# Attention moments: the feature products of two heads in eight made by GpSimd, the other six by VectorE

## The chip, the core and the metric

The kernel runs on one core of a Trainium2 chip. The core has four compute engines with a queue each: TensorE (PE; its weight loads are the rows PEld), VectorE (DVE), ScalarE (ACT) and GpSimd (POOL). SyncE (SP) issues transfers. Each engine takes its instructions in order, and engines wait for one another by semaphores. The metric is the device time of the whole program in microseconds, as the median over several executions.

## The reference, cut to what matters

The program is one layer: a normalization, a graph network over 50000 edges, an attention, and a feed-forward stage with eight experts. The change lies in the attention, which replaces the softmax by a second-order polynomial of the normalized keys k and queries q. What it needs of keys and values are sums over all 3125 rows, called moments here:

```
kn = normalize(k) * scale
kv_mod = einsum('bhni,bhnj,bhne->bhije', kn, kn, vN)   # second moments
kv     = einsum('bhnd,bhne->bhde', kn, vN)             # first moments
vsum   = sum(vN)
y = A * einsum(qn, qn, kv_mod) + scale**2 * einsum(qn, kv) + scale**4 * vsum
```

There are 8 heads of 32 columns. Since kn[i] * kn[j] is symmetric, the kernel forms for each row and head only the 17 cyclic diagonals kn[j] * kn[j + d], d = 0 to 16, each of 32 products: 544 products a head. These are the features.

## The kernel before, in words

The stage is the function mix_moments. Its first part (up to about 112 us) normalizes rows and makes queries. Then the moments run over 25 tiles of 128 rows (the last has 64), unrolled in the program, each engine with its own list:

- TensorE, for tile i: project(i + 2) makes keys and values of the tile after next into one of two banks pkv (L447, L448). Then, once feat of tile i has come, the 16 matmuls of tile i (L510, L513), four for each pair of heads, add features times values into the banks pm. The last signals mm.
- ScalarE: spread(i + 1) squares the keys of the next tile and copies its values (L550, L555). Then copies(i): the first 16 columns of each head are repeated behind the 32 (L572, signal wrap), so that a cyclic shift is a plain slice, and the keys are copied into the feature tile (L575, signal linear). Then scale(i + 1), a square root (L564).
- VectorE: squares(i + 1) sums the squares of a head (L699), features(i, 0) and features(i, 2) are two products (L728), inverse(i + 1) is a maximum and a reciprocal on 8 columns (L705, L706), features(i, 4), extend(i + 1) writes the normalized keys of the next tile into ext (L714), and features(i, 6) signals feat.
- GpSimd clears the buffer shared (L436) before the first tile and then has nothing to do until the stage is over.

One features call covers two heads: a tensor_tensor of 128 partitions by 1088 products. Both inputs are slices of the same tile ext in SBUF, the first read 17 times over, the second shifted by one column for each diagonal. The tiles ext and F (the features) have two buffers each. So features(i, 0) waits for wrap of tile i and for mm of tile i - 2, and extend waits for the features of the tile two back. There is no planner here; each engine's order is that of the loops.

After the last mm, VectorE (L769) and ScalarE (L621) copy the sums out of the banks, and the function mix_answers, then the graph network and the experts follow.

Of the kernel before, what the change touches and what calls it, by code (L numbers as in the profile page):

```python
# [10 lines left out]
ALU = mybir.AluOpType  # L11
ACT = mybir.ActivationFunctionType
AX = mybir.AxisListType

N, C, E = 3125, 256, 50000
STEPS, TYPES = 3, 3
# [11 lines left out]
NODST = 4000  # L28
EROWS = E // P
EREST = E - EROWS * P  # L30
EB = 4
# [13 lines left out]
HEADS, HD = 8, 32  # L45
ND = HD // 2 + 1
# [125 lines left out]
def mix_moments(nc, A, acc, xnT, ident, ones, q_cols, K, edges, rows_to, cols_to):  # L172

    with ExitStack() as ctx:
        sem = scoped(nc, ctx)

        def sb(name, shape, dt=F32):
            return ctx.enter_context(nc.sbuf_tensor(f"mk_{name}", shape, dt))
# [7 lines left out]
        KTILES = (NP + P - 1) // P  # L186
# [3 lines left out]
        def kt(i):  # L190
            return min(P, NP - i * P)
# [9 lines left out]
        factor = sb("factor", [P, KC, PLACES])  # L201
# [8 lines left out]
        sq = [sb(f"sq{b}", [P, C]) for b in range(2)]  # L210
        ss = [sb(f"ss{b}", [P, 3, HEADS]) for b in range(2)]
        ext = [sb(f"ext{b}", [P, HEADS, HD + HD // 2]) for b in range(2)]
        room = sb("F", [P, 2 * HEADS * NW])
        F = [room[:, b * HEADS * NW:(b + 1) * HEADS * NW].rearrange("p (h f) -> p h f", h=HEADS) for b in range(2)]
        vf = [sb(f"vf{b}", [P, HEADS, VD]) for b in range(3)]
        sums = shared[:, :].rearrange("p (m f h) -> p m f h", m=KC, h=QUAD)
# [16 lines left out]
        ptt = ps("ptt", [P, 2, KC, PT])  # L233
        pkv = [ps(f"pkv{b}", [P, 2 * C]) for b in range(2)]
        S = {n: sem(f"mk_{n}") for n in ("in", "w_in", "bq2", "zero", "mask", "wq", "set", "biased", "bq_in", "bq_sum", "bq", "q_sum", "q_out", "q_norm", "q_root", "q_dve", "q_spread", "q_new",
                                         "kv", "sq", "v", "ss", "root", "small", "ext", "wrap", "linear", "feat", "mm", "sums", "turned", "factor", "out")}
        n_z, n_x, n_t, n_c, n_o, n_g, n_l, n_b, n_v, n_s, n_r = (sem(f"norm_{n}") for n in (
            "zeroed", "rows", "turned", "copied", "stored", "high", "low", "stats", "var", "std", "inverse"))
        x_in = [sem(f"norm_x_in{g}") for g in range(GROUPS)]
# [11 lines left out]
        def place(j):  # L251

            return pm[j // 15][:, j % 15 * VD:(j % 15 + 1) * VD]

        def load_edges(e, k, name):
# [4 lines left out]
            e.dma_start(ei[0:n, k, 3, :], a[3 * P * P:EROWS * P].rearrange("(r q) -> r q", q=P)).then_inc(e_in, 16)  # L260
            e.dma_start(ei[n:n + 1, k, 3, 0:EREST], a[EROWS * P:E].rearrange("(r q) -> r q", r=1)).then_inc(e_in, 16)

# [75 lines left out]
        def dve_moments(e, g):  # L338
            e.wait_ge(x_in[g], 16 if g < GROUPS - 1 else 32)
            for i in range(4 * g, 4 * g + 4):  # L340
                e.bn_stats(stats[:, i, :], acc[:, i, :]).then_inc(n_b, 1)
            e.wait_ge(n_b, 8 * g + 4)
            for i in range(4 * g, 4 * g + 4):
                e.bn_aggr(mv[:, i, :], stats[:, i, :]).then_inc(n_b, 1)
            e.wait_ge(n_b, 8 * g + 8)
            e.tensor_scalar(rstd[:, 4 * g:4 * g + 4], mv[:, 4 * g:4 * g + 4, 1], 1e-5, None, ALU.add).then_inc(n_v, 1)
# [38 lines left out]
        def pe_turn(e, j):  # L385
# [5 lines left out]
                    mm = e.transpose(ptt[:, t, k, :], xr[(2 * j + t) % 4][:, k * P:(k + 1) * P], ident[0:PT, 0:PT])  # L391
            mm.then_inc(n_t, 1)

        with nc.Block() as block:
            @block.sync
            def _(e):
# [24 lines left out]
            @block.gpsimd  # L421
            def _(e):
                e.memset(anti[:, :], 0.0).then_inc(e_io, 1)
                e.wait_ge(e_io, 1)
                e.affine_select(out=anti[:, :], in_=anti[:, :], compare_op=ALU.not_equal, fill=1.0,
                                base=1 - P, pattern=[[1, P]], channel_multiplier=1).then_inc(e_io, 1)
                e.memset(mask[:, :], 1.0 / N).then_inc(S["zero"], 1)
                e.wait_ge(S["zero"], 1)

                e.affine_select(out=mask[:, :], in_=mask[:, :], compare_op=ALU.is_ge, fill=0.0, base=KLAST - 1,  # L430
                                pattern=[[0, 1]], channel_multiplier=-1).then_inc(S["mask"], 1)
                e.memset(ends[:, :], 0.0).then_inc(S["zero"], 1)
                for b in range(2):
                    e.wait_ge(q_stored[b], 32 * KC * ((GROUPS + 1 - b) // 2))
                e.wait_ge(S["q_norm"], GROUPS)
                e.memset(shared[:, :], 0.0).then_inc(S["zero"], 1)  # L436

            @block.tensor
            def _(e):
                def project(i):  # L440
                    n = kt(i)
                    if i >= 2:
                        e.wait_ge(S["sq"], i - 1)
                        e.wait_ge(S["v"], i - 1)
                        e.wait_ge(S["ext"], i - 1)
                    for k in range(KC):
                        e.matmul(pkv[i % 2][0:n, :], xnT[:, k, i * P:i * P + n], w[:, k, C:3 * C], start=(k == 0), stop=False)  # L447
                    e.matmul(pkv[i % 2][0:n, :], ones3[:, 0:n], bias3[:, 0:2 * C], start=False, stop=True).then_inc(S["kv"], 1)  # L448
# [51 lines left out]
                for i in range(KTILES):  # L500
                    n = kt(i)
                    if i + 2 < KTILES:
                        project(i + 2)
                    e.wait_ge(S["v"], i + 1)
                    e.wait_ge(S["linear"], i + 1)
                    e.wait_ge(S["feat"], i + 1)
                    for h in range(0, HEADS, 2):
                        o = h // 2 * TAIL
                        for d in range(2):
                            e.matmul(pm[h // 2][64 * d:64 * d + VD, 0:CUT], vf[i % 3][0:n, h + d, :], F[i % 2][0:n, h + d, 0:CUT],  # L510
                                     start=(i == 0), stop=(i == KTILES - 1), skip_group_check=True)
                        for d in range(2):
                            mm = e.matmul(pm[4][64 * d:64 * d + VD, o:o + TAIL], vf[i % 3][0:n, h + d, :], F[i % 2][0:n, h + d, CUT:NW],  # L513
                                          start=(i == 0 and h == 0), stop=(i == KTILES - 1), skip_group_check=True)
                    mm.then_inc(S["mm"], 1)

                e.wait_ge(S["sums"], 12)
                for j in range(KC * PLACES):
                    o = diagonal(j) * HD
                    mm = e.matmul(place(j), sums[0:ROWS, j // PLACES, o:o + HD, :].rearrange("p i h -> p (i h)"), unit[0:ROWS, :], start=(j % 15 == 0), stop=True, skip_group_check=True)  # L520
# [111 lines left out]
            def _(e):  # L632
# [75 lines left out]
                def extend(i):  # L708
                    n = kt(i)
                    if i >= 2:  # L710
                        e.wait_ge(S["feat"], i - 1)
                        e.wait_ge(S["linear"], i - 1)
                    e.wait_ge(S["kv"], i + 1)
                    e.tensor_tensor(ext[i % 2][0:n, :, 0:HD], pkv[i % 2][0:n, 0:C].rearrange("p (h d) -> p h d", h=HEADS),  # L714
                                    ss[i % 2][0:n, 2, :].unsqueeze(2).to_broadcast([n, HEADS, HD]), ALU.mult).then_inc(S["ext"], 1)

                def features(i, h):

                    n = kt(i)
                    x = ext[i % 2]  # L720
                    a = x[0:n, :, :].ap
                    E = HD + HD // 2
                    turned = bass.AP(x[0:n, :, :].tensor, x[0:n, h:h + 1, :].offset, [list(a[0]), [E, 2], [1, ND], [1, HD]])
                    if h == 0:
                        e.wait_ge(S["wrap"], i + 1)
                        if i >= 2:
                            e.wait_ge(S["mm"], i - 1)
                    ins = e.tensor_tensor(F[i % 2][0:n, h:h + 2, 0:ND * HD].rearrange("p h (d j) -> p h d j", d=ND),  # L728
                                          x[0:n, h:h + 2, 0:HD].unsqueeze(2).to_broadcast([n, 2, ND, HD]), turned, ALU.mult)
                    if h == HEADS - 2:  # L730
                        ins.then_inc(S["feat"], 1)
                dve_moments(e, 0)
                dve_moments(e, 1)
                dve_tiles(e, 0)
# [17 lines left out]
                squares(0)  # L752
                inverse(0)
                extend(0)
                for i in range(KTILES):
                    if i + 1 < KTILES:
                        squares(i + 1)
                    features(i, 0)
                    features(i, 2)
                    if i + 1 < KTILES:  # L760
                        inverse(i + 1)
                    features(i, 4)
                    if i + 1 < KTILES:
                        extend(i + 1)
                    features(i, 6)
                e.wait_ge(S["mm"], KTILES)
                e.wait_ge(S["zero"], 3)
                for t in range(HEADS // 2):
# [9 lines left out]
                for m in range(3):  # L778
                    a, b = 15 * m, min(15 * m + 15, KC * PLACES)
# [1175 lines left out]
```

## Time and profile before

| | us |
|---|---|
| median of 3 runs | 3060.28 (3055.79 to 3067.04) |
| the profiled execution: its own time | 3079.78 |
| its span in the profile | 3078.1 |
| TensorE busy in the span | 2647.3 (86%) |
| VectorE busy | 1593.7 (52%) |
| GpSimd busy | 1334.5 (43%) |
| the moments, from the first features to the last matmul of the last tile | 120.75 to 288.09 |

The profiled execution took 19.5 us more than the median. Times in the trace are counted from the span's start. A row of the timeline that ends in x2 or more merges instructions of one kind that follow each other on the engine; the value in square brackets is the idle time ahead of it and what ended it.

### The profile page before, as it was taken

Reading aid. Unit: us, or ns where it says so; the run is one execution under the profiler, and the core shown is the slowest. Engines: PE = TensorE matmul, PEld = TensorE weight load, DVE = VectorE, ACT = ScalarE, POOL = GpSimd, SP = SyncE. Lnnn points to the kernel's source line nnn. Section 1 sums busy time; section 2 is a strip of 40 time slices with the busy share of each in tenths; the row PEclk is TensorE's granted clock in tenths of the full one; section 3 lists DMA queues with packets and bytes.
Section 4 is the critical chain, followed back from the end, with each engine's and each line's share of the span. In section 5 each row is a group of like instructions: output and inputs, shape, how many; then the busy total and the mean of one; then the engine's idle time right before and its main releaser. Section 6 shows DMA issues by size and latency. Waiting matters only on the chain. (4 is left out here: it accounts for less than half of the span.)

```text
span 3078.1 us, 39296 instructions
## 1 busy us (share of the span) xinstructions
PE 2647.3 (86%) x13041; PEld 1704.6 (55%) x13041; DVE 1593.7 (52%) x3119; ACT 642.6 (21%) x1180; POOL 1334.5 (43%) x1375
## 2 busy tenths in 40 slices
PE   5898899669988989688999897798898875899997
PEld 3434455355555556454555555654445455788886
DVE  6798877335555555254555552466667684111110
ACT  3211100111111114111111114122212231333222
POOL 0000000356666661666666643666666600333433
PEclk8898999879999999799999998899999995999998
DMA  4300765434444442444444434433444413133223
GB/s 128 130 1 1 263 238 192 152 91 131 142 143 130 143 125 86 142 127 128 128 142 144 130 105 139 131 114 113 128 129 122 122 50 113 32 89 90 65 63 71
DMA packets 201473, 362.85 MB, mean 118 GB/s; under 512 B 27937, under 2 KB 156109, under 8 KB 201104
## 3 DMA queue, kind: packets, MB, share of 16 engines
q0 software_dynamic: 67776, 169.95, 20.1%
q1 hardware_dynamic: 129564, 186.48, 18.1%
q10 hardware_dynamic: 3956, 4.19, 0.5%
q8 instruction: 95, 1.56, 0.2%
q14 instruction: 82, 0.67, 0.1%
HBM read 293.37 MB, written 70.34 MB: 118 GB/s over the span
## 5 line engine op out<-in xcount | busy, mean ns | idle before, releaser
L1443 POOL DMA_INDIRECT g_ring<-h_rows,idx x780 | 768.2, 985 | 400.9 <-issue 199.3
L1114 PE MATMUL g_pagg<-g_onehot,g_ring 128*128 128x144 f16 x4704 | 425.7, 231 | 196.5 <-issue 187.8
L1114 PEld LDWEIGHTS g_pagg<-g_onehot,g_ring 128*128 128x128 f16 x4704 | 343.3, 100 | 452.7 <-issue 433.6
L1285 DVE TENSOR_TENSOR g_agg<-g_agg,g_pagg 128x288 f32 x585 | 265.4, 454 | 402.0 <-remote 233.1
L1443 POOL DMA_INDIRECT g_ring<-xn_rows,idx x390 | 386.6, 991 | 197.7 <-issue 102.3
L1288 DVE SCALAR_TENSOR_TENSOR g_onehot<-iota_keys,shift,keys 128x288 f16<-128x288 f16 x585 | 299.6, 513 | 0.6 <-issue 0.6
L1191 PE MATMUL g_pr<-g_agg,g_wc 128*128 128x448 f32 (+1 forms) x576 | 231.5, 524 | 15.2 <-issue 9.5
L1377 DVE SCALAR_TENSOR_TENSOR g_t<-g_ph,g_bh,g_rT 128x448 f32<-128x448 f32 (+1 forms) x144 | 89.9, 624 | 290.4 <-remote 209.2
L1191 PE MATMUL g_pz<-g_agg,g_wc 128*128 128x448 f32 (+1 forms) x576 | 230.8, 523 | 1.8 <-issue 1.7
L1191 PE MATMUL g_pr<-g_hT,g_wh 128*128 128x448 f32 (+1 forms) x576 | 226.0, 513 | 6.4 <-issue 6.3
L1191 PE MATMUL g_pz<-g_hT,g_wh 128*128 128x448 f32 (+1 forms) x576 | 221.6, 505 | 9.3 <-issue 6.3
L1191 PE MATMUL g_ph<-g_hT,g_wh 128*128 128x448 f32 (+1 forms) x576 | 224.0, 512 | 2.6 <-issue 2.5
L1191 PE MATMUL g_pi<-g_agg,g_wc 128*128 128x448 f32 (+1 forms) x576 | 222.8, 509 | 2.6 <-issue 2.5
L1239 ACT ACTIVATE g_nT<-g_t,g_bi 128x448 f32<-128x448 f32 (+1 forms) x144 | 89.7, 623 | 646.6 <-DVE g_t L1384 401.8
L1921 DVE TENSOR_TENSOR f_ys<-f_bank,f_b 128x256 f32<-128x256 f32 x58 | 24.6, 425 | 381.1 <-PE f_bank L1870 319.5
L1870 PE MATMUL f_bank<-f_w,f_hid 128*128 128x256 f32 x928 | 207.9, 382 | 6.0 <-ACT f_hid L1892 6.0
L1862 PE MATMUL f_bank<-f_slotsT,f_w 128*128 x928 | 207.7, 382 | 1.0 <-ACT f_slotsT L1885 1.0
L1436 POOL DMA_INDIRECT g_ring<-xn_rows,g_pre_idx x2 | 2.1, 1074 | 465.3 <-DVE g_pre_idx L1264 465.0
L1870 PEld LDWEIGHTS f_bank<-f_w,f_hid 128*128 128x128 f32 x928 | 173.9, 190 | 35.2 <-issue 12.7
L1862 PEld LDWEIGHTS f_bank<-f_slotsT,f_w 128*128 128x128 f32 x928 | 178.1, 192 | 26.0 <-issue 1.4
L1235 ACT ACTIVATE g_rT<-g_pr,g_brz 128x448 f32<-128x448 f32 (+1 forms) x144 | 84.5, 587 | 416.2 <-remote 281.8
L1892 ACT ACTIVATE f_hid<-f_bank,f_b 128x256 f32<-128x256 f32 x232 | 108.9, 474 | 247.0 <-PE f_bank L1862 246.8
(353 smaller groups left out, 3409.2 us busy)
## 6 DMA issues: line engine op xcount, KB each, us to landing
ma_R<-q_cols SPq DMA_DIRECT2D x27, 896.0 KB, 9.8
f_w<-in_L_ffn_W SPq DMA_DIRECT2D x16, 1024.0 KB, 7.7
h_cols<-g_hn SPq DMA_DIRECT2D x36, 448.0 KB
h_rows<-g_rows SPq DMA_DIRECT2D x36, 448.0 KB
g_hT<-h_cols SPq DMA_DIRECT2D x36, 448.0 KB
mix_R<-q_cols SPq DMA_DIRECT2D x15, 896.0 KB, 10.0
g_ring<-h_rows,idx POOLq DMA_INDIRECT x780
ma_R<-q_cols SPq DMA_DIRECT2D x9, 1120.0 KB, 5.6
```

What stands on the lines that cost most here:

```text
L1114: mm = e.matmul(pg[:, k * TYPES:(k + 1) * TYPES, :].rearrange("p t d -> p (t d)"), ring[:, slab, c, o:o + P], hot[:, c, :], start=(c == 0 ...
L1191: mm = e.matmul(p[:, 0:W], w, x, start=(first and k == 0), stop=(final and k == KC - 1), skip_group_check=True)
L1235: e.activation(rT[:, 0:W], pr[:, 0:W], ACT.Sigmoid, bias=brz[:, t, m:m + 1]).then_inc(S["r"], 1)
L1239: e.activation(nT[:, 0:W], t1[:, 0:W], ACT.Tanh, bias=bi[:, t, 4 + m:5 + m]).then_inc(S["n"], 1)
L1285: e.tensor_tensor(agg[:, :, bass.ds(o, DT)], agg[:, :, bass.ds(o, DT)], pagg[b % BANKS][:, :, :], ALU.add).then_inc(S["added"], 1)
L1288: e.scalar_tensor_tensor(out=onehot[:, b % 4, :, :], in0=iota_keys[:, :].unsqueeze(1).to_broadcast([P, BATCH, NKEY]), scalar=shift[:, 0:1] ...
L1377: e.scalar_tensor_tensor(out=t1[:, 0:W], in0=ph[:, 0:W], scalar=bh[:, t, 4 + m:5 + m], in1=rT[:, 0:W], op0=ALU.add, op1=ALU.mult).then_inc ...
L1443: e.indirect_dma_start(ring[:, b % SLABS, c, :], None, tables[s], bass.IndirectOffsetOnAxis(ap=idx[:, o:o + 1], axis=0)).then_inc(landed[b ...
L1862: mm = e.matmul(p1[m % 4], w1[:, x % 2, k, m * P:(m + 1) * P], slotsT[:, k, bass.ds(t * ST, ST)], start=(k == 0), stop=(k == KC - 1))
L1870: mm = e.matmul(p2[c], hid[:, m, c * P:(c + 1) * P], w2[:, x % 2, m, :], start=(m == 0), stop=(m == HC - 1))
L1892: e.activation(hid[:, m, :], p1[m % 4], ACT.Gelu, bias=b1[:, x, m:m + 1]).then_inc(S["hidden"], 1)
L1921: e.tensor_tensor(ys[:, c, :], p2[c], b2[:, x, :], ALU.add).then_inc(S["plain"], 1)
```

## The change

The function features moves out of VectorE's block, gets the engine as an argument, and is called by two engines. VectorE makes heads 0 to 5 of each tile and signals feat with features(i, 4). GpSimd, behind its clearing of shared, makes heads 6 and 7 of all 25 tiles and signals a new semaphore, feat_last. The features instruction itself is the same on both engines. Both wait for wrap of the tile and mm of the tile two back. TensorE waits for feat before the first pair of heads, as before, and for feat_last before the last pair. extend waits for both signals of the tile two back, since both engines read ext. The pieces of the diff below are, in order, the function, GpSimd's list, TensorE's, extend, and VectorE's loop over tiles.

```diff
+        def features(e, i, h):
+            n = kt(i)
+            x = ext[i % 2]
...
+            if h in (0, HEADS - 2):
+                e.wait_ge(S["wrap"], i + 1)
+                if i >= 2:
+                    e.wait_ge(S["mm"], i - 1)
+            return e.tensor_tensor(F[i % 2][0:n, h:h + 2, 0:ND * HD].rearrange("p h (d j) -> p h d j", d=ND),
+                                  x[0:n, h:h + 2, 0:HD].unsqueeze(2).to_broadcast([n, 2, ND, HD]), turned, ALU.mult)
...
@@ -434,6 +448,8 @@
                 e.memset(shared[:, :], 0.0).then_inc(S["zero"], 1)
+                for i in range(KTILES):
+                    features(e, i, HEADS - 2).then_inc(S["feat_last"], 1)
@@ -505,6 +521,8 @@
                     for h in range(0, HEADS, 2):
+                        if h == HEADS - 2:
+                            e.wait_ge(S["feat_last"], i + 1)
@@ -709,26 +727,12 @@
                     if i >= 2:
                         e.wait_ge(S["feat"], i - 1)
+                        e.wait_ge(S["feat_last"], i - 1)
@@ -755,14 +759,13 @@
                         squares(i + 1)
-                    features(i, 0)
-                    features(i, 2)
+                    features(e, i, 0)
+                    features(e, i, 2)
                     if i + 1 < KTILES:
                         inverse(i + 1)
-                    features(i, 4)
+                    features(e, i, 4).then_inc(S["feat"], 1)
                     if i + 1 < KTILES:
                         extend(i + 1)
-                    features(i, 6)
```

VectorE's list for one tile in the middle of the loop, before: mk_ss are the sums of squares, mk_ext the normalized keys, mk_F the features, and L728 the four products.

```order
L699 TENSOR_REDUCE mk_ss<-mk_sq 128x8 [waits mk_ext,mk_sq]
L728 TENSOR_TENSOR mk_F<-mk_ext 128x2x544 [waits mk_mm,mk_wrap]
L728 TENSOR_TENSOR mk_F<-mk_ext 128x2x544
L705 TENSOR_SCALAR mk_ss<-mk_ss 128x8 [waits mk_root]
L706 RECIPROCAL mk_ss<-mk_ss 128x8 [waits mk_out]
L728 TENSOR_TENSOR mk_F<-mk_ext 128x2x544 [waits mk_out]
L714 TENSOR_TENSOR mk_ext<-mk_pkv,mk_ss 128x8x32 [waits mk_kv,mk_linear,mk_feat]
L728 TENSOR_TENSOR mk_F<-mk_ext 128x2x544
```

The same place after the change, where features stands in line 405:

```order
L717 TENSOR_REDUCE mk_ss<-mk_sq 128x8 [waits mk_ext,mk_sq]
L405 TENSOR_TENSOR mk_F<-mk_ext 128x2x544 [waits mk_mm,mk_wrap]
L405 TENSOR_TENSOR mk_F<-mk_ext 128x2x544
L723 TENSOR_SCALAR mk_ss<-mk_ss 128x8 [waits mk_root]
L724 RECIPROCAL mk_ss<-mk_ss 128x8 [waits mk_out]
L405 TENSOR_TENSOR mk_F<-mk_ext 128x2x544 [waits mk_out]
L733 TENSOR_TENSOR mk_ext<-mk_pkv,mk_ss 128x8x32 [waits mk_linear,mk_kv,mk_feat_last,mk_feat]
```

The product behind the extension is gone, and the extension has one wait more. GpSimd's list from its setup on, after the change (before, the clearing of mk_shared was the last of the stage):

```order
L444 AFFINE_SELECT mk_mask<-mk_mask 128x1 [waits mk_zero]
L446 MEMSET mk_ends 128x4
L450 MEMSET mk_shared 128x4608 [waits mk_q_norm,mk_q_stored1,mk_q_stored0]
L405 TENSOR_TENSOR mk_F<-mk_ext 128x2x544 [waits mk_wrap] x2
L405 TENSOR_TENSOR mk_F<-mk_ext 128x2x544 [waits mk_mm,mk_wrap] x22
L405 TENSOR_TENSOR mk_F<-mk_ext 64x2x544 [waits mk_mm,mk_wrap]
```

Twenty-five products stand here now, one for each tile, each behind the same two signals as the first product of VectorE.

## Rows read from the trace of the kernel before

**Rows 1.** The page, part 1: busy us, share of the span, instructions of each engine.

```profile
PE 2647.3 (86%) x13041; PEld 1704.6 (55%) x13041; DVE 1593.7 (52%) x3119; ACT 642.6 (21%) x1180; POOL 1334.5 (43%) x1375
```

**Rows 2.** Stretches: width; busy PE, PEld, DVE, ACT, POOL; granted clock; DMA share, GB/s.

```profile
120.00:142.00 22.00, 17.36 (x79) 5.87 (x79) 17.81 (x24) 4.10 (x16) 0.00 (x0) 0.84 0.32 122
142.00:272.00 130.00, 125.32 (x740) 46.43 (x740) 119.81 (x161) 24.94 (x100) 0.00 (x0) 1.00 0.00 1
```

**Rows 3.** Groups, 112 to 292 us: busy, mean ns, idle before and its releaser.

```profile
L510 PE MATMUL mk_pm<-mk_F,mk_vf 128*33 128x512 f32 (+1 forms) x400 | 101.9, 607 | 12.9 <-DVE mk_F L728 12.9
```

**Rows 4.** Timeline of TensorE: the first matmuls of three tiles in a row.

```profile
200.74 1.05 PE L510 MATMUL mk_pm<-mk_F,mk_vf 128*33 128x512 f32 x4
...
207.56 1.05 PE L510 MATMUL mk_pm<-mk_F,mk_vf 128*33 128x512 f32 x4 [0.49 <-DVE mk_F L728]
...
213.81 1.05 PE L510 MATMUL mk_pm<-mk_F,mk_vf 128*33 128x512 f32 x4
```

**Rows 5.** Timeline of VectorE: one tile, from squares to the last product.

```profile
207.52 0.42 DVE L699 TENSOR_REDUCE mk_ss<-mk_sq 128x8 f32<-128x256 f32 x1
207.99 2.50 DVE L728 TENSOR_TENSOR mk_F<-mk_ext 128x1088 f32<-128x1088 f32 x2
210.40 0.17 DVE L705 TENSOR_SCALAR mk_ss<-mk_ss 128x8 f32<-128x8 f32 x1
...
210.84 1.29 DVE L728 TENSOR_TENSOR mk_F<-mk_ext 128x1088 f32<-128x1088 f32 x1
212.05 0.42 DVE L714 TENSOR_TENSOR mk_ext<-mk_pkv,mk_ss 128x256 f32<-128x256 f32 x1
212.38 1.28 DVE L728 TENSOR_TENSOR mk_F<-mk_ext 128x1088 f32<-128x1088 f32 x1
```

**Rows 6.** Timeline of ScalarE: the copy that gives wrap in the same tile.

```profile
207.65 0.31 ACT L572 ACTIVATE mk_ext<-mk_ext 128x128 f32<-128x128 f32 x1
```

**Rows 7.** Timeline of GpSimd and VectorE ahead of the first tile.

```profile
115.11 3.94 POOL L436 MEMSET mk_shared<- 128x4608 f32 x1 [111.08 <-DMA q_cols<-mk_shared]
...
117.41 0.42 DVE L699 TENSOR_REDUCE mk_ss<-mk_sq 128x8 f32<-128x256 f32 x1 [4.85 <-ACT mk_sq L550]
...
118.10 0.97 DVE L705 TENSOR_SCALAR mk_ss<-mk_ss 128x8 f32<-128x8 f32 x1 [0.28 <-ACT mk_ss L564]
```

**Rows 8.** An overlap in the experts' stage, and line 1815 (ns, min/median/max).

```profile
2908.30 0.42 DVE L1923 TENSOR_TENSOR f_ys<-f_ys,f_slot_weight 128x256 f32<-128x256 f32 x1
2908.40 0.37 POOL L1815 COPY f_past<-f_idx 128x2 int32 x1
...
L1815 POOL COPY f_past<-f_idx x29: 191/196/367, 2642.2 to 3054.6; 128x2 int32 x29
```

**Rows 9.** Groups of GpSimd: busy us, mean ns.

```profile
L436 POOL MEMSET mk_shared<- 128x4608 f32 x1 | 3.9, 3938 | 111.1 <-DMA q_cols<-mk_shared 111.1
L425 POOL TENSOR_SCALAR_AFFINE_SELECT mk_F<-mk_F 128x128 f32<-128x128 f32 x1 | 0.3, 294 | 0.1
L430 POOL TENSOR_SCALAR_AFFINE_SELECT mk_mask<-mk_mask 128x1 f32<-128x1 f32 x1 | 0.2, 187 | 0.1
```

**Rows 10.** Timeline of the start: first matmuls of tiles 0 and 2, squares between them.

```profile
126.56 1.92 PE L510 MATMUL mk_pm<-mk_F,mk_vf 128*33 128x512 f32 x4 [4.37 <-DVE mk_F L728]
...
135.93 0.42 DVE L699 TENSOR_REDUCE mk_ss<-mk_sq 128x8 f32<-128x256 f32 x1 [3.61 <-ACT mk_sq L550]
...
142.22 1.05 PE L510 MATMUL mk_pm<-mk_F,mk_vf 128*33 128x512 f32 x4 [0.49 <-DVE mk_F L728]
```

**Rows 11.** Timeline of the end: first matmuls of tiles 22 to 24, and the last.

```profile
272.89 1.05 PE L510 MATMUL mk_pm<-mk_F,mk_vf 128*33 128x512 f32 x4 [0.69 <-DVE mk_F L728]
...
279.20 1.05 PE L510 MATMUL mk_pm<-mk_F,mk_vf 128*33 128x512 f32 x4 [2.21 <-DVE mk_F L728]
...
284.01 1.05 PE L510 MATMUL mk_pm<-mk_F,mk_vf 64*33 64x512 f32 x4 [0.72 <-DVE mk_F L728]
...
287.78 0.31 PE L513 MATMUL mk_pm<-mk_F,mk_vf 64*33 64x65 f32 x4
```

More of the change, by code:

```diff
@@ L235, in mix_moments @@
         S = {n: sem(f"mk_{n}") for n in ("in", "w_in", "bq2", "zero", "mask", "wq", "set", "biased", "bq_in", "bq_sum", "bq", "q_sum", "q_out", "q_norm", "q_root", "q_dve", "q_spread", "q_new",
-                                         "kv", "sq", "v", "ss", "root", "small", "ext", "wrap", "linear", "feat", "mm", "sums", "turned", "factor", "out")}
+                                         "kv", "sq", "v", "ss", "root", "small", "ext", "wrap", "linear", "feat", "feat_last", "mm", "sums", "turned", "factor", "out")}
         n_z, n_x, n_t, n_c, n_o, n_g, n_l, n_b, n_v, n_s, n_r = (sem(f"norm_{n}") for n in (
@@ L392, in pe_turn @@
             mm.then_inc(n_t, 1)
+        def features(e, i, h):
+            n = kt(i)
+            x = ext[i % 2]
+            a = x[0:n, :, :].ap
+            E = HD + HD // 2
+            turned = bass.AP(x[0:n, :, :].tensor, x[0:n, h:h + 1, :].offset, [list(a[0]), [E, 2], [1, ND], [1, HD]])
+            if h in (0, HEADS - 2):
[4 more added lines that the diff above has]
+                                  x[0:n, h:h + 2, 0:HD].unsqueeze(2).to_broadcast([n, 2, ND, HD]), turned, ALU.mult)
         with nc.Block() as block:
@@ L715, in extend @@
                                     ss[i % 2][0:n, 2, :].unsqueeze(2).to_broadcast([n, HEADS, HD]), ALU.mult).then_inc(S["ext"], 1)
[L717 to L731, printed above, removed]
                 dve_moments(e, 0)
```

## The prediction

> **What bounds the kernel now.** The page comes first: TensorE is busy 86% of the span and VectorE 52% [rows 1], but the change touches only the moments, about 167 of 3078 us, so everything is read there. The busy time by stretch shows two engines close to full in the middle of that stage: from 142 to 272 us TensorE is busy 125.3 of 130 us at a granted clock of 1.00 (2.4 GHz), VectorE 119.8, GpSimd not at all [rows 2]. The groups then say who waits: TensorE stood 12.9 us in front of the features' matmuls, all of it on VectorE's products [rows 3]. That sum is the most that a faster VectorE can give back in TensorE's waits.
>
> The timeline of TensorE shows the rhythm. Its tiles start 6.82 and then 6.25 us apart; ahead of the one at 207.56 it waited 0.49 us, ahead of the one at 213.81 not at all [rows 4]. So 6.25 us is TensorE's own work for a tile, and every second tile VectorE is a little late. From tile 2 at 142.22 to tile 22 at 272.89 it is 20 tiles in 130.67 us, 6.53 us each [rows 10, 11].
>
> The timeline of VectorE gives the steps of a tile from start to start [rows 5]: squares 0.47, two products 2.41, maximum and reciprocal 0.44, third product 1.21, extension 0.33, fourth product 1.28. Together 6.14 us, nearly TensorE's 6.25.
>
> **What goes.** VectorE loses the fourth product, and its tile falls to 4.86 us. That alone would leave TensorE the only bound, at 6.25.
>
> **What is added on GpSimd.** The trace has no two-input product on GpSimd, so its cost is bounded. Clearing 4608 columns took 3938 ns, 0.85 ns a column. The select that reads and writes took 294 ns for 128 columns and 187 for one, so 0.84 ns a column over some 0.19 us of fixed time [rows 9]. A product reads two inputs. If GpSimd makes one pass for each input and writes meanwhile, it is 0.19 + 1088 x 1.68 ns = 2.0 us; if both reads and the write each take a pass, 0.19 + 1088 x 2.52 = 2.9 us. I take the middle, 2.45 us, as an estimate. The floor, all in one pass, would be 1.1 us. The Trainium skill (GPSIMD Engine Reference, section 3.1) gives 4497 ns for a two-input add of 2048 fp32 columns; as an estimate for 1088 that is 2.4 us, and no run here shows it yet.
>
> By itself 2.45 us is hidden: GpSimd has a whole tile of 6.25 us, its inputs are ready with wrap, and TensorE needs the last pair only after three others.
>
> **What the two engines do to each other.** This decides the sign. Two places of the trace show GpSimd and VectorE in SBUF at the same time. GpSimd's clearing ran from 115.11 to 119.05. VectorE's maximum on 8 columns, which takes 0.17 us elsewhere [rows 5], began at 118.10 and took 0.97, so that it ended 0.02 us behind the clearing; the sum of squares at 117.41 ran its usual 0.42 in the middle of it [rows 7]. The other way round, GpSimd's two-column copy, median 196 ns, took 370 when it began 0.10 us behind a VectorE product of two SBUF operands, and ended at 2908.77, 0.05 us behind that product [rows 8]. It is one copy of 29, but to the hundredth. In both places the second did not go slower; it stood until the first was through.
>
> No row shows a VectorE product standing behind a GpSimd product. The Trainium skill (SBUF — State Buffer, section Who interferes with whom) says that a VectorE instruction with two SBUF inputs and a GpSimd instruction that reads SBUF exclude each other, and that the second to issue blocks fully; both rows above agree with it, and by it the products take turns.
>
> So I add the products up: three of VectorE and one of GpSimd for each tile, one after the other. Only what doesn't need the shared access can lie beside GpSimd's 2.45 us. The order decides how much that is. GpSimd's product waits for wrap, as VectorE's first does; wrap ends at 207.96 and the product starts at 207.99 [rows 5, 6]: both engines come free to start at the same moment, behind squares and extension. If GpSimd gets its turn between the first two products, nothing is beside it: 4.86 + 2.45 = 7.3 us. If it gets it behind the second, part of maximum and reciprocal (0.2 us) is: 7.1. I take 7.2 us a tile, with 6.75 to 7.65 for GpSimd's 2.0 to 2.9 us. This is over TensorE's 6.25, so TensorE, which waited 0.49 us in every second tile, waits about 0.95 in each. The clock stays: behind the wait of 2.21 us the four matmuls took 1.05 us as elsewhere [rows 11].
>
> **The sum** on the last matmul of tile 24, which ends at 288.09 [rows 11], and behind which both copying engines wait:
> - Start. Features of tile 0 without the fourth product and the extension ahead of it are 1.5 us earlier, but 2.3 later for GpSimd's turn: +0.8. TensorE, cold there (1.92 us for four matmuls that take 1.05 later), keeps that until the squares at 135.93 [rows 10]. From there the first tile behind them costs 0.7 us more: +1.5 at tile 2.
> - Middle. 20 tiles by 7.2 - 6.53: +13.4.
> - End. Tile 23 follows tile 22 after 7.2 instead of 6.31 us [rows 11]: +0.9. Tile 24, without the next tile's work, after the extension 0.33, three products 3.7 and GpSimd's 2.45, 6.4 instead of 4.81: +1.6.
>
> Together +17 us; with 2.0 to 2.9 us on GpSimd +7 to +27. The new wait of extend costs nothing, since the features of two tiles back are then over by a tile. Nothing later gives it back: the answers need the moments, and TensorE stands meanwhile. On the profiled execution's 3079.78 us that is 3097; on the median, 19.5 us lower, 3077.
>
> **Rivals.**
> 1. *The products don't exclude each other* (other side). Then TensorE alone bounds the stage. The start gains 1.5 us, the ten or so waits of 0.49 go (4.9), and of the waits of 0.69, 2.21 and 0.72 at the end 2.7: -9 us, 3051. The two overlaps [rows 7, 8] speak against it, but neither is a pair of products. It decides as soon as a tile of VectorE with its stalls is under 6.25 us, that is, with under 1.4 us of stall.
> 2. *GpSimd's request loses to products in a row* and gets its turn only behind the third. Then extension and squares, 0.80 us, lie beside it, and a tile takes 4.86 + 2.45 - 0.80 = 6.5 us, what it takes now: 3060. That VectorE starts its second product before the first is over (1.20 us apart at 1.29 each) speaks for it.
> 3. *GpSimd's product is much slower*, since each input is read by a pattern with repeats or shifts that the select and the clearing don't have. With 4 us a tile takes 8.75 us: 20 x 2.2 + 6 = +50, 3110; with 5 us +75.
>
> **Chances.** The forecast (turns, 2.0 to 2.9 us) 0.52, rival 1 0.15, rival 2 0.15, rival 3 0.18. The measurement tells 0.5%, 15.3 us, from no change. Of the forecast's +7 to +27 somewhat more than half lies above that (0.29), and rival 3 nearly all (0.18): slower 0.47. The rest of the forecast with rivals 1 and 2 is the same to measurement, 0.51. Faster needs more than TensorE's bound leaves, 0.02. The range reaches from rival 1, 3050, to +35 us, 3095, which leaves out most of rival 3; the forecast alone is 3067 to 3087.
>
> **What would show it.** In the changed kernel's trace: GpSimd's products of 2.0 to 2.9 us where nothing is beside them; in each tile one VectorE product (or the maximum on 8 columns) that lasts about 2 us longer, ending with GpSimd's; tiles of TensorE 7.2 us apart with a wait near 0.95 on VectorE. If VectorE's products all keep 1.29 us beside a running GpSimd product, step two is wrong and rival 1 holds. If they stand, but in the shadow of extension and squares, rival 2. If TensorE waits at the last pair of heads, on feat_last, GpSimd is the bound, which I expect nowhere but perhaps in the last tile.

## The result, and the profile after

| | before | after |
|---|---|---|
| median, 20 runs each | 3062.98 us | 3072.82 us |
| ratio, 95% interval | | 1.0035 (1.0027 to 1.0043) |
| span of the profiled execution | 3078.1 us | 3081.0 us |
| from the first features to the last matmul of tile 24 | 167.3 us | 177.4 us |

The change costs 9.8 us in the medians, 10.7 by the ratio. The forecast was +17 us, 3077 against a median of 3060.28; the measured 3072.82 lies in the range and in the forecast's own +7 to +27. By the prediction's bound of 0.5% it counts as no change. The two profiled spans differ by 2.9 us only, since single executions differ by more than the effect (those before lie 16 us apart) and the first features began at 120.75 us before and 119.50 after. So the trace is read by the stage's own length, which grew by 10.1 us.

The groups of TensorE in the changed kernel, 112 to 310 us; this row answers to [rows 3]:

```profile
L528 PE MATMUL mk_pm<-mk_F,mk_vf 128*33 128x512 f32 (+1 forms) x400 | 103.4, 613 | 20.9 <-DVE mk_F L405 20.9
```

TensorE's waits for VectorE grew from 12.9 to 20.9 us although VectorE has a quarter of its products less. The busy time by stretch, with the columns of [rows 2], shows the engine that now fills the time:

```profile
142.00:272.00 130.00, 119.75 (x703) 46.58 (x699) 127.72 (x132) 25.42 (x93) 63.47 (x19) 1.00 0.00 1
```

VectorE is busy for 127.7 of 130 us, 119.8 before, and TensorE for 119.8, 125.3 before. The timelines of VectorE and GpSimd over one tile say why:

```profile
197.44 4.54 DVE L405 TENSOR_TENSOR mk_F<-mk_ext 128x1088 f32<-128x1088 f32 x2
201.91 0.16 DVE L723 TENSOR_SCALAR mk_ss<-mk_ss 128x8 f32<-128x8 f32 x1
...
202.34 1.29 DVE L405 TENSOR_TENSOR mk_F<-mk_ext 128x1088 f32<-128x1088 f32 x1
203.55 0.42 DVE L733 TENSOR_TENSOR mk_ext<-mk_pkv,mk_ss 128x256 f32<-128x256 f32 x1
203.88 0.41 DVE L717 TENSOR_REDUCE mk_ss<-mk_sq 128x8 f32<-128x256 f32 x1
204.34 4.53 DVE L405 TENSOR_TENSOR mk_F<-mk_ext 128x1088 f32<-128x1088 f32 x2
```

```profile
197.48 3.35 POOL L405 TENSOR_TENSOR mk_F<-mk_ext 128x1088 f32<-128x1088 f32 x1 [3.55 <-ACT mk_ext L590]
```

The two products at 197.44 take 4.54 us together; before, they took 2.50 [rows 5]. A piece of the timeline that begins behind the first shows the second by itself:

```profile
198.65 3.33 DVE L405 TENSOR_TENSOR mk_F<-mk_ext 128x1088 f32<-128x1088 f32 x1
```

GpSimd's product runs to 200.83. VectorE's second product is issued at 198.65 and is over at 201.98, so it does its work in the 1.15 us behind GpSimd's end. The first product, beside which GpSimd's began 0.04 us later, keeps its 1.29. GpSimd's product shows 3.32 to 3.35 us in all tiles; by the theory below it stood behind the first product for the beginning of that time. VectorE's tile is 204.34 - 197.44 = 6.90 us. TensorE's tiles follow at that pace:

```profile
203.78 1.05 PE L528 MATMUL mk_pm<-mk_F,mk_vf 128*33 128x512 f32 x4 [0.58 <-DVE mk_F L405]
...
210.67 1.05 PE L528 MATMUL mk_pm<-mk_F,mk_vf 128*33 128x512 f32 x4 [0.57 <-DVE mk_F L405]
...
217.56 1.05 PE L528 MATMUL mk_pm<-mk_F,mk_vf 128*33 128x512 f32 x4 [0.57 <-DVE mk_F L405]
```

They are 6.89 us apart, with a wait of 0.57 or 0.58 us in each, where [rows 4] had 6.82 and 6.25 in turn and a wait in every second.

### The profile page after: what moved, and what is told of

It is laid out like the page before. It is cut to its first block and busy times, and to the rows that moved or that the text cites. A ratio compares the mean times of both kernels' runs of the same rounds, so it can differ in the third digit from the quotient of the medians.

```text
span 3081.0 us, 39342 instructions
## 1 busy us (share of the span) xinstructions
PE 2649.5 (86%) x13041; PEld 1704.8 (55%) x13041; DVE 1610.9 (52%) x3094; ACT 644.1 (21%) x1180; POOL 1414.0 (46%) x1400
## 5 line engine op out<-in xcount | busy, mean ns | idle before, releaser
L1194 PE MATMUL g_pz<-g_agg,g_wc 128*128 128x448 f32 (+1 forms) x576 | 222.1, 507 | 0.5 <-issue 0.5
L1823 POOL DMA_INDIRECT acc_rows<-f_ys,f_past x58 | 92.6, 1596 | 140.9 <-DMA acc_rows<-f_ys,f_past 88.4
```

The costliest lines, as they stand in the source:

```text
L1194: mm = e.matmul(p[:, 0:W], w, x, start=(first and k == 0), stop=(final and k == KC - 1), skip_group_check=True)
L1823: e.indirect_dma_start(acc_rows, bass.IndirectOffsetOnAxis(ap=past[:, c:c + 1], axis=0), ys[:, c, :], None, compute_op=ALU.add).then_inc(x ...
```

## The experiments

The theory is that the two engines take turns: a VectorE product with both inputs in SBUF and a GpSimd instruction that reads SBUF exclude each other for the whole instruction. The rivals are that the loss comes from the new waits, that both engines run at once but slower, that GpSimd's product itself needs 3.34 us, and that any GpSimd instruction in SBUF collides. Each kernel is the changed one with one edit.

**No work on GpSimd.**

```diff
-                    features(e, i, HEADS - 2).then_inc(S["feat_last"], 1)
+                    e.wait_ge(S["wrap"], i + 1)
+                    if i >= 2:
+                        e.wait_ge(S["mm"], i - 1)
+                    e.sem_inc(S["feat_last"], 1)
...
+                    e.memset(F[b][:, HEADS - 2:HEADS, 0:ND * HD], 0.0)
```

The last line, ahead of the tiles, sets the features that nobody makes to zero.

> GpSimd only waits and signals; the features of heads 6 and 7 are left out (they stay at zero), all else is the changed kernel. This prices the change without any work on GpSimd. Turns (each GpSimd product excludes VectorE's products while it runs): no stall is left, VectorE's tile is 4.86 us, TensorE's tiles 6.25 us apart without waits, about 9 us under the kernel before, ratio 0.997. Rival (the loss comes from the new signals and waits, not from the product): tiles stay near 6.9 us and the time near the changed kernel's, ratio 1.0035.

Measured: 3051.31 us, ratio 0.9964 (0.995 to 0.9979). From tile 1 to tile 21 TensorE's tiles follow each other at 6.25 us, and of its waits for VectorE's products, 4.1 us, three at the ends of the stage are left. The timeline of TensorE, and its waits from 112 to 300 us (us in total, times, longest):

```profile
205.66 1.05 PE L531 MATMUL mk_pm<-mk_F,mk_vf 128*33 128x512 f32 x4
...
211.91 1.05 PE L531 MATMUL mk_pm<-mk_F,mk_vf 128*33 128x512 f32 x4
...
PE mk_pm L531 <- DVE mk_F L405: 4.1, 3, 2.3
```

Signals and waits alone cost nothing; the loss needs the product. It also prices the prediction's rival 1: 10 us under before by the medians, 11 by the ratio, where the sum said 9.

**GpSimd only writes.** A clearing of the same 1088 columns takes the product's place, behind the same two waits.

```diff
-                    features(e, i, HEADS - 2).then_inc(S["feat_last"], 1)
...
+                    e.memset(F[i % 2][0:kt(i), HEADS - 2:HEADS, 0:ND * HD], 0.0).then_inc(S["feat_last"], 1)
```

> GpSimd clears the features of heads 6 and 7 of each tile instead of making them (these two heads' features are left out), so it writes 1088 columns and reads nothing. Turns with reading as the condition: VectorE's three products keep 1.29 us beside the clearing, tiles 6.25 us apart, as with no work on GpSimd, ratio 0.9965. Rival (any GpSimd instruction in SBUF shuts VectorE's products out, as the clearing shut out the maximum ahead of the first tile): the second product is longer by about 0.9 us in each tile; TensorE's 6.25 us still cover it, so that only the trace tells.

Measured: 3053.67 us, ratio 0.9966 (0.9955 to 0.9977). The timelines of VectorE and of GpSimd in this kernel:

```profile
204.17 2.49 DVE L405 TENSOR_TENSOR mk_F<-mk_ext 128x1088 f32<-128x1088 f32 x2
```

```profile
204.19 1.01 POOL L455 MEMSET mk_F<- 128x1088 f32 x1 [5.24 <-ACT mk_ext L593]
```

The clearing lies within the first product, and neither is longer for it: two products take 2.49 us as before, and the clearing's 1.01 us is near the 0.93 that 0.85 ns a column [rows 9] gives. So GpSimd does not collide with the products merely by writing SBUF. In every tile the clearing began 0.02 us behind the first product and was over 0.18 us before the second; no run shows a product that is issued while GpSimd clears.

**GpSimd reads one input and writes.** A copy takes the product's place, behind the same two waits.

```diff
-                    features(e, i, HEADS - 2).then_inc(S["feat_last"], 1)
...
+                    e.tensor_copy(F[i % 2][0:n, HEADS - 2:HEADS, 0:ND * HD].rearrange("p h (d j) -> p h d j", d=ND),
+                                  ext[i % 2][0:n, HEADS - 2:HEADS, 0:HD].unsqueeze(2).to_broadcast([n, 2, ND, HD])).then_inc(S["feat_last"], 1)
```

> GpSimd copies the keys of heads 6 and 7 into the 1088 columns of features instead of multiplying (these two heads' features are not the products), so it reads one input and writes. Turns with reading as the condition: GpSimd stands behind VectorE's first product, then VectorE's second stands for what the copy takes alone, about 1.1 us less 0.2, so 2.1 to 2.3 instead of 1.29; VectorE's tile 5.8 us, under TensorE's 6.25, ratio 0.9965 to 0.9975. Rival (only two inputs on GpSimd collide): VectorE's products keep 1.29 us.

Measured: 3056.88 us, ratio 0.9985 (0.997 to 0.9999). The timelines of VectorE and of GpSimd:

```profile
205.84 3.39 DVE L405 TENSOR_TENSOR mk_F<-mk_ext 128x1088 f32<-128x1088 f32 x2
```

```profile
205.87 2.22 POOL L456 COPY mk_F<-mk_ext 128x1088 f32<-128x1088 f32 x1 [4.03 <-ACT mk_ext L595]
```

Now the copy stands behind the first product, and the second product behind the copy, to 208.09; the pair takes 0.90 us longer. The copy begins 0.03 us behind the first product, as the clearing did, and only the copy stands. So reading on GpSimd is the condition, and one input is enough. TensorE's tiles stay at 6.25 us in the middle, since a VectorE tile of 5.8 us is covered. The ratio came out above the expected 0.9965 to 0.9975 but holds it in its interval.

**GpSimd's product in two halves.**

```diff
...
-                    features(e, i, HEADS - 2).then_inc(S["feat_last"], 1)
+                    features(e, i, HEADS - 2, 1)
+                    features(e, i, HEADS - 1, 1).then_inc(S["feat_last"], 1)
```

The new fourth argument is the number of heads in one instruction; VectorE's products keep two.

> GpSimd makes heads 6 and 7 in two instructions of 544 products each. Turns: each half takes a turn of about 1.0 us, the first behind VectorE's first product, the second behind its second or third, so that two VectorE instructions in each tile are about 1 us longer instead of one by 2.04; maximum and reciprocal lie beside a part: tiles 6.7 to 6.95 us, ratio 1.002 to 1.0035. Rival (both engines run at once at a lower rate): the products that overlap are all stretched a little, no single one by a whole turn.

Measured: 3072.93 us, ratio 1.0047 (1.0029 to 1.0065), tiles 6.88 us apart. The timelines of VectorE over one tile, and of GpSimd's two halves in it:

```profile
206.00 3.51 DVE L405 TENSOR_TENSOR mk_F<-mk_ext 128x1088 f32<-128x1088 f32 x2
209.44 1.17 DVE L724 TENSOR_SCALAR mk_ss<-mk_ss 128x8 f32<-128x8 f32 x1
...
210.88 1.29 DVE L405 TENSOR_TENSOR mk_F<-mk_ext 128x1088 f32<-128x1088 f32 x1
```

```profile
206.05 4.53 POOL L405 TENSOR_TENSOR mk_F<-mk_ext 128x544 f32<-128x544 f32 x2 [2.34 <-ACT mk_ext L591]
```

Instead of one stall of 2.04 us there are two of 1.0: one in the second product, one in the maximum on 8 columns, which takes 0.17 us elsewhere [rows 5]. First and third product keep 1.29, but for the last tile, which has no maximum: there the third product stands instead (2.29 us). The engines alternate, VectorE, GpSimd, VectorE, GpSimd, and nothing is stretched a little: the rival that both run at a lower rate falls. The ratio came out above the expected 1.0035 but holds it in its interval.

**GpSimd's turn put elsewhere.** The product of a tile waits until VectorE has made its third.

```diff
                 for i in range(KTILES):
+                    e.wait_ge(S["feat"], i + 1)
                     features(e, i, HEADS - 2).then_inc(S["feat_last"], 1)
```

> GpSimd's product of a tile waits for VectorE's third product of the same tile, so that its turn begins beside the extension and the squares (0.80 us), which leave the shared access alone. Turns: the product, 2.1 us when it is alone, holds up the next tile's first product by about 1.3 us (2.6 instead of 1.29); VectorE's tile is 4.86 + 2.1 - 0.8 = 6.2 us, TensorE's 6.25, last pair ready 2.2 us after the other three, which take 2.96: 5 to 9 us under the kernel before, ratio 0.997 to 0.9985. Rival (the 3.34 us are GpSimd's own length, no standing): the last pair waits some 0.45 us in each tile, 6.7 us a tile, 3 us over the kernel before, ratio 1.001, and VectorE's first product stands longer.

Measured: 3055.88 us, ratio 0.999 (0.9979 to 1.0002). GpSimd and VectorE in this kernel:

```profile
207.75 2.24 POOL L405 TENSOR_TENSOR mk_F<-mk_ext 128x1088 f32<-128x1088 f32 x1 [4.08 <-DVE mk_F L405]
```

```profile
207.59 0.42 DVE L734 TENSOR_TENSOR mk_ext<-mk_pkv,mk_ss 128x256 f32<-128x256 f32 x1
208.64 0.42 DVE L718 TENSOR_REDUCE mk_ss<-mk_sq 128x8 f32<-128x256 f32 x1 [0.63 <-ACT mk_sq L569]
209.11 3.23 DVE L405 TENSOR_TENSOR mk_F<-mk_ext 128x1088 f32<-128x1088 f32 x2
```

With nothing to stand behind, GpSimd's product is 2.24 us, not 3.34. The extension and the squares run beside it at their 0.42. The next pair of products is 0.73 us longer instead of 2.04, in this tile, where VectorE had waited 0.63 us for the squares anyway; at tile 22 it is 1.1 us longer. TensorE's tiles are 6.25 us apart up to tile 18 and 6.31 for the four behind it, and the stage is 160.0 us long, 7.4 less than before. The measured ratio says 3 us with an interval from -6 to +1, less than the 5 to 9 expected, so that a gain is not proved by the program's time, only by the stage's length.

**VectorE with one input in SBUF.** ScalarE copies the normalized keys into a PSUM bank that the stage doesn't use, in two buffers, and VectorE takes the repeated input from there. GpSimd's product is the change's own.

```diff
+        kp = [bank[:, b * C:(b + 1) * C].rearrange("p (h d) -> p h d", h=HEADS) for b in range(2)]
...
+                    e.activation(kp[i % 2][0:n, :, :], ext[i % 2][0:n, :, 0:HD], ACT.Copy).then_inc(S["keys"], 1)
...
+                    e.wait_ge(S["keys"], i + 1)
-                    features(e, i, 0)
-                    features(e, i, 2)
+                    features(e, i, 0, kp[i % 2])
+                    features(e, i, 2, kp[i % 2])
...
-                    features(e, i, 4).then_inc(S["feat"], 1)
+                    features(e, i, 4, kp[i % 2]).then_inc(S["feat"], 1)
...
```

> ScalarE copies the normalized keys of a tile into a free PSUM bank, and VectorE's products take their first input there, so that each has one input in SBUF; GpSimd's product is unchanged. Turns, with two SBUF inputs as the condition: VectorE's products keep about 1.3 us beside a running GpSimd product, which takes about 2.1 us from the start instead of 3.34; tiles 6.25 us apart, 6 to 9 us under the kernel before, ratio 0.997 to 0.998. Rival (the engines exclude each other whatever the inputs, or the loss comes from reading the same tile): one product in each tile lasts 3.3 us as in the changed kernel, tiles 6.9 us or more, ratio 1.0035.

Measured: 3056.09 us, ratio 0.9976 (0.9963 to 0.9989). The timelines of VectorE and of GpSimd in one tile:

```profile
206.40 0.42 DVE L720 TENSOR_REDUCE mk_ss<-mk_sq 128x8 f32<-128x256 f32 x1 [1.04 <-ACT mk_sq L570]
207.15 2.49 DVE L407 TENSOR_TENSOR mk_F<-mk_ptt,mk_ext 128x1088 f32<-128x1088 f32 x2 [0.33 <-ACT mk_ptt L593]
209.56 0.16 DVE L726 TENSOR_SCALAR mk_ss<-mk_ss 128x8 f32<-128x8 f32 x1
```

```profile
206.92 2.25 POOL L407 TENSOR_TENSOR mk_F<-mk_ext 128x1088 f32<-128x1088 f32 x1 [4.00 <-ACT mk_ext L592]
```

Both engines now multiply at once, on the same tile ext, and neither stands: the pair takes 2.49 us from 207.15, GpSimd's product 2.25 from 206.92. So it is neither the common tile nor the pair of products as such that collides, but VectorE's second SBUF input. This holds for the products; the maximum on 8 columns, with one input, stood behind GpSimd all the same (last section). VectorE waits 1.04 us a tile for ScalarE's squares, which wait for TensorE's projection, and TensorE's tiles are 6.25 us apart from tile 1 to 21. This version beats both kernels: 5 us faster than the one before by the medians and 7 by the ratio, 17 faster than the change.

## Why the prediction was right

**What the engines do to each other** was the step that decided, and it held: products take turns. The two overlaps [rows 7, 8] had shown a stand-still of other instructions; the changed kernel shows it for the products, the halves show it alternating, and the clearing, the copy and the PSUM input show the condition. The Trainium skill (SBUF — State Buffer, section Who interferes with whom) names that condition: two SBUF inputs on VectorE against a reading GpSimd instruction, blocked for the whole instruction. All three experiments agree with it: 2.49 us for the pair beside a clearing, 3.39 beside a copy, 2.49 beside a product when one VectorE input is in PSUM. The prediction said that both earlier overlaps agree with this rule, but only [rows 8] does. In [rows 7] the clearing reads nothing and the maximum has one SBUF input, so that this stand-still lies outside the condition, and what causes it no run here shows.

**What goes** was right. Without work on GpSimd VectorE's tile falls under TensorE's 6.25 us, and TensorE alone bounds the stage.

**What is added on GpSimd** is the term that was mis-sized. I took the middle, 2.45 us, between two passes (2.0) and three (2.9). Alone it is 2.24, below that and below the 2.4 us estimated beside it, and nearer to two passes, though no run shows the passes themselves. The stall that it causes is 2.03 to 2.04. I also took 0.1 of overlap where 0.2 was found: a tile of 4.86 + 2.03 = 6.89 us, not 7.2. The turn fell between the first and the second product, the case that I had priced higher.

**The sum** by its terms, measured from the first features on:

| | said | measured | from |
|---|---|---|---|
| to tile 2 | +1.5 | +0.8 | 22.25 after, 21.47 before |
| tiles 2 to 22 | +13.4 | +7.1 | 137.80 after, 130.67 before |
| tile 22 to the end | +2.5 | +2.2 | 17.38 after, 15.20 before |
| sum | +17 | +10.1 | |

Nearly all of the miss is the middle: 0.31 us a tile too much, 20 times. The last rows of the changed kernel, which answer to [rows 11]:

```profile
279.56 1.05 PE L528 MATMUL mk_pm<-mk_F,mk_vf 128*33 128x512 f32 x4 [0.79 <-DVE mk_F L405]
...
286.44 1.05 PE L528 MATMUL mk_pm<-mk_F,mk_vf 128*33 128x512 f32 x4 [2.79 <-DVE mk_F L405]
...
287.40 1.73 PE L528 MATMUL mk_pm<-mk_F,mk_vf 128*33 128x512 f32 x4
...
289.07 1.99 PE L528 MATMUL mk_pm<-mk_F,mk_vf 128*33 128x512 f32 x4
...
292.86 1.05 PE L528 MATMUL mk_pm<-mk_F,mk_vf 64*33 64x512 f32 x4 [0.64 <-DVE mk_F L405]
...
296.63 0.31 PE L531 MATMUL mk_pm<-mk_F,mk_vf 64*33 64x65 f32 x4
```

**The chances and the range.** That the time counts as no change is in part luck. The forecast's own point, +17 us, lay above the 15.3 us asked of a change, and no change led by 0.51 to 0.47 only with the 0.30 given to rivals 1 and 2, which the runs refute. The shorter turn brought the time under the bound. The range, 3050 to 3095, held the forecast and two of three rivals, so the time alone says little for the mechanism; the traces do.

**The rivals.** Rival 1 (no exclusion) is refuted by the 3.33 us product. The two kernels in which nothing is excluded, without work on GpSimd and with PSUM inputs, came out 11 and 7 us under the kernel before by the ratio, where it said 9. Rival 2 (GpSimd's request loses to products in a row) is refuted by its own ground: though VectorE issues its second product before the first is over, GpSimd, which asked first, came first. Rival 3 (a much slower product) is refuted by 2.24 us alone. What the trace shows as 3.34 would have looked like it.

**What would show it.** TensorE waits for VectorE in each tile, as said, but 0.57 us and not 0.95. Most of that is the shorter tile, 6.89 for 7.2; the rest is that a tile behind a wait takes TensorE 6.32 us (6.89 less 0.57), not 6.25. Against the prediction, the long VectorE product did not end with GpSimd's, but 1.15 us behind it. TensorE waits at the last pair of heads, on feat_last, in no tile. The granted clock was 1.00 in the middle, as before, but not at the end (last section).

## What to carry to other kernels

Work moved from VectorE to GpSimd is no second pair of hands when VectorE's instructions read two inputs from SBUF and GpSimd's read SBUF too: count the GpSimd instruction's own length into VectorE's tile, and look for overlaps anywhere in the trace that show who stands, and compare what each instruction there reads. Before giving up on the split, look at what else VectorE does: one input moved to PSUM brought the tiles from 6.89 us to the 6.25 that TensorE sets, and a turn laid beside the extension and the sum of squares to 6.25 and, at the end, 6.31. On GpSimd a duration in the profile can hold standing time; take a length from a place where nothing is beside it.

## What the runs showed that I had not expected

- GpSimd's copy of 1088 columns needs 0.96 us when its turn comes (first product issued at 205.84 and over 1.29 later, copy over at 208.09), where the product, counted the same way in the changed kernel (first product over at 198.73, GpSimd's at 200.83), needs 2.10. The second input more than doubles the turn.
- In the changed kernel the matmuls behind the wait of 2.79 us at tile 23 slowed: four took 1.05, then 1.73 and 1.99 us (rows above). From 289 to 291 us the granted clock was 0.50, the lower of its two levels (1.2 GHz); the row below has the columns of [rows 2]. The prediction had argued from a wait of 2.21 us, behind which all stayed at 1.05, that the clock stays up. It cost nothing here, since tile 24 waited another 0.64 us for VectorE.

```profile
289.00:291.00 2.00, 2.00 (x15) 0.81 (x13) 2.00 (x1) 0.00 (x0) 1.36 (x1) 0.50 0.00 0
```

- The maximum on 8 columns stands behind a reading GpSimd instruction too (1.17 us with the halves), as it stood behind the clearing [rows 7], though it has one input. The sum of squares and the extension never did, in any run.
- The trace of the kernel before held the other side of the condition as well. Four copies of line 1815 [rows 8] began beside a product of L1921, which has one of its two inputs in the PSUM tile f_bank, and took their usual 0.19 to 0.20 us. One of them:

```profile
3040.21 0.42 DVE L1921 TENSOR_TENSOR f_ys<-f_bank,f_b 128x256 f32<-128x256 f32 x1 [10.28 <-PE f_bank L1870]
3040.26 0.19 POOL L1815 COPY f_past<-f_idx 128x2 int32 x1
```
